# Node stage of a graph kernel: 1/degree row by a broadcast DMA, gates in three banks, heads added one by one

**Trace summary.** One profiled execution on the slowest core, in us unless ns is written; L12 is line 12 of the kernel. 1 busy time (PEld: TensorE's weight loads), 2 busy tenths in 40 slices (PEclk: granted clock), 3 DMA queues, 4 the chain that ended last, 5 costly groups with the idle time before them and its releaser, 6 DMA issues. The chain is left out here.

```text
span 3128.8 us, 44495 instructions
## 1 busy us (share of the span) xinstructions
PE 1872.7 (60%) x12429; PEld 1422.4 (45%) x12429; DVE 1752.5 (56%) x5731; ACT 535.4 (17%) x1466; POOL 1992.7 (64%) x2002
## 2 busy tenths in 40 slices
PE   6210000424444444429999999999984566666666
PEld 5210000323444443325566567777753455455555
DVE  6987666433333333346666765666456666666664
ACT  1000000100000000012223223322211222222221
POOL 0277777767777777767665655666201777777774
PEclk9999999999999999999999999999955778777787
DMA  4622222010000000012121111112100111111111
GB/s 145 208 78 78 79 88 68 4 36 15 15 15 15 15 14 14 15 45 47 44 55 43 45 42 43 43 43 55 31 8 9 17 18 18 18 17 17 18 18 15
DMA packets 111352, 125.74 MB, mean 40 GB/s; under 512 B 56587, under 2 KB 86586, under 8 KB 111163
## 3 DMA queue, kind: packets, MB, share of 16 engines
q1 hardware_dynamic: 47796, 87.51, 9.1%
q0 software_dynamic: 62944, 36.28, 7.8%
q10 hardware_dynamic: 548, 1.29, 0.1%
HBM read 99.76 MB, written 27.73 MB: 41 GB/s over the span
## 5 line engine op out<-in xcount | busy, mean ns | idle before, releaser
L1242 POOL DMA_INDIRECT mid_rows<-h1rows,next_index x525 | 530.3, 1010 | 319.1 <-issue 165.8
L1896 POOL DMA_INDIRECT last_rows<-node,next_index x525 | 518.8, 988 | 295.4 <-issue 291.7
L899 POOL DMA_INDIRECT drows<-load,posd x525 | 527.7, 1005 | 168.3 <-issue 159.5
L443 POOL DMA_INDIRECT slots<-rec,srow x392 | 399.3, 1019 | 255.3 <-issue 255.3
L1317 PE MATMUL mid_bank<-mid_sums,w 125*64 125x126 f32 x3200 | 456.8, 470 | 7.4 <-ACT mid_sums L1280 7.4
L1958 PE MATMUL last_bank<-last_mixed,last_bas 128*125 128x192 f32 x1050 | 296.2, 458 | 243.4 <-DVEq L2038 243.4
L959 PE MATMUL send_bank<-oh,bas 128*126 128x6 f32 x1050 | 227.3, 356 | 314.8 <-DVE bas L1035 314.8
L1958 PEld LDWEIGHTS last_bank<-last_mixed,last_bas 128*125 128x125 f32 x1050 | 263.4, 275 | 274.4 <-issue 245.9
L1306 PE MATMUL mid_bank<-mid_mixed,mid_bas 128*125 128x384 f32 x1050 | 353.1, 492 | 53.3 <-DVEq L1411 53.3
L1317 PEld LDWEIGHTS mid_bank<-mid_sums,w 125*64 125x64 f32 x3200 | 320.5, 164 | 137.3 <-ACT mid_sums L1280 15.4
L959 PEld LDWEIGHTS send_bank<-oh,bas 128*126 128x126 f32 x1050 | 225.8, 336 | 332.4 <-issue 331.1
(11 more groups left out here) (303 smaller groups left out, 2265.7 us busy)
## 6 DMA issues: line engine op xcount, KB each, us to landing
blkrow<-key_rows SPq DMA_DIRECT2D x28, 896.0 KB, 8.0
drow<-drows SPq DMA_DIRECT2D x26, 798.0 KB
lorow<-key_rows SPq DMA_DIRECT2D x28, 525.0 KB, 9.7
drows<-empty_d SPq DMA_DIRECT2D x1, 10773.0 KB, 55.9
drows<-load,posd POOLq DMA_INDIRECT x525, 2.2
mid_rows<-h1rows,next_index POOLq DMA_INDIRECT x525, 2.6
last_rows<-node,next_index POOLq DMA_INDIRECT x525, 2.5
slots<-rec,srow POOLq DMA_INDIRECT x392
```

The source lines that it names most:

```text
L443: nc.gpsimd.indirect_dma_start(slots_dram[:, :], bass.IndirectOffsetOnAxis(ap=srow[h][:, t:t + 1], axis=0), rec[h][:, t, :], None, bounds_ ...
L899: nc.gpsimd.indirect_dma_start(drows_dram[:, :], bass.IndirectOffsetOnAxis(ap=posd[g][:, b:b + 1], axis=0), load[g][:, b, :], None, bounds ...
L1242: nc.gpsimd.indirect_dma_start(rows[g][:, b, :], None, h1_dram[:, :], bass.IndirectOffsetOnAxis(ap=t.index[g][:, b:b + 1], axis=0)).then_i ...
L1896: nc.gpsimd.indirect_dma_start(rows[g][:, b, :], None, node3_dram[:, :], bass.IndirectOffsetOnAxis(ap=t.index[g][:, b:b + 1], axis=0)).the ...
```

**Timings so far.**

| what | value |
|---|---|
| median of three runs | 3128.52 us (3128.14 to 3130.15) |
| profiled execution: its own time, its span | 3130.76 us, 3128.8 us |
| whole span, busy | TensorE 60%, VectorE 56%, ScalarE 17%, GpSimd 64% |
| 2278.6 to 2287.0 us (start of the node stage) | TensorE 7.67 us, VectorE 1.15 us, ScalarE 1.41 us busy |
| 2287.0 to 2372.0 us (loop over the groups) | TensorE 74.63 us, VectorE 55.26 us, ScalarE 11.50 us busy; granted clock 0.54 |
| gate matmuls (L1664), 25 chunks | 51.0 us busy |
| indirect DMA queue (q0), whole span | 62944 packets, 7.8% of 16 engines' span |

**Computes.**

```python
# attention and GRU
alpha = ee / denom[dst]
agg = segment_sum(feat[src] * alpha[:, :, None], dst, N)
gi = agg.reshape(N, H * F) @ W_ih.T + b_ih        # sum over the 4 heads
gh = h @ W_hh.T + b_hh
r = sigmoid(i_r + h_r); z = sigmoid(i_z + h_z); n = tanh(i_n + r * h_n)
...
# node network
h = elu(segment_sum(msg, row) / max(deg, 1)[:, None] + stn2_b)
h = elu(h @ stn3_w + stn3_b)
t = h @ stn4_w + stn4_b
```

**Modification.** The row of 1/degree, which TensorE spread over 64 partitions by products with the identity, is stored to DRAM at the start of the middle stage and read back at the start of the node stage by two broadcast DMAs. The gates use three PSUM banks instead of two. ScalarE scales the first head into `gi`, and VectorE adds the three others one by one, where it multiplied all four at once and then reduced over the heads. The reciprocals of a chunk (`share`) are taken one chunk ahead.

```diff
 # middle stage, SyncE
+            sp.dma_start(inv_dram.rearrange("(c p) -> p c", p=CN), k.inv_deg[:, :],
+                         allow_slow_non_contiguous=True).then_inc(inv_out, 16)
             load_drows(0)
...
 # node stage, SyncE
+            for c0, c1 in ((0, 8), (8, NC)):
+                sp.dma_start(inv_row[:, c0 * CN:c1 * CN], inv_dram[c0 * CN:c1 * CN].rearrange("(o n) -> o n", o=1)
+                             .to_broadcast([HID, (c1 - c0) * CN])).then_inc(node3_out, 16)
+                sp.wait_ge(node3_out, 16)
             sp.dma_start(k.slot[:, :, :].rearrange("p b w -> p (b w)"),
...
 # node stage, ScalarE
-            def row_out(q):
...
-                nc.scalar.copy(inv_row[:, q % 2, 0:width(q)], bank[7][0:HID, 0:width(q)]).then_inc(inv_row_set, 1)
+            def first_head(c):
+
+                act.wait_ge(rden_set, c + 1)
+                nc.scalar.mul(gi[:, c, :], gate_bank[c % NGATE][0:CN, 0:G3], rden[:, c % NGATE, 0:1]).then_inc(head_set, 1)
 
             act.wait_ge(first_in, 16)
             first_indices(nc, k)
-            row_out(0)
...
+            first_head(0)
+            first_head(1)
+            for q in range(NQ):
+                act.wait_ge(v_neg, q + 1)
+                nc.scalar.activation(e[:, q % 2, 0:width(q)], e[:, q % 2, 0:width(q)], ACT.Exp).then_inc(v_exp, 1)
                 if q >= 1:
...
+                first_head(2 * q + 2)
+                first_head(2 * q + 3)
...
 # node stage, TensorE
-        gate_bank = (bank[0], bank[1])
+        gate_bank = (bank[0], bank[1], bank[7])
...
             def add_halves(q):
 
-                if q >= 1:
-                    pe.wait_ge(inv_row_set, q)
-                for c in range(width(q) // CN):
-                    nc.tensor.matmul(bank[7][0:HID, c * CN:(c + 1) * CN],
-                                            k.inv_deg[:, 4 * q + c:4 * q + c + 1].to_broadcast([CN, HID]),
-                                            k.ident[0:CN, 0:CN], start=True, stop=True)
...
+            gates(2)
             for q in range(NQ):
-                gates(2 * q + 2)
+                gates(2 * q + 3)
                 layer3(q)
                 if q + 2 < NQ:
                     add_halves(q + 2)
-                gates(2 * q + 3)
+                gates(2 * q + 4)
...
 # node stage, VectorE
+            def share(c):
+
+                ps = gate_bank[c % NGATE][0:CN, 0:HEADS * HW].rearrange("n (h g) -> n h g", h=HEADS)
+                dve.wait_ge(gi_done, c + 1)
+                link(nc.vector.tensor_scalar(rden[:, c % NGATE, :], ps[:, :, G3:HW].rearrange("n h o -> n (h o)"), 1e-30,
+                                             None, ALU.max))
+                link(nc.vector.reciprocal(rden[:, c % NGATE, :], rden[:, c % NGATE, :]))
+                dve.sem_inc(rden_set, 1)
+
             def gates_out(c):
 
...
-                link(nc.vector.tensor_tensor(gih[c % 2][:, :, :], ps[:, :, 0:G3],
-                                             rden[:, c % 2, :].unsqueeze(2).to_broadcast([CN, HEADS, G3]), ALU.mult))
+                dve.wait_ge(head_set, c + 1)
+                for h in range(1, HEADS):
+                    link(nc.vector.scalar_tensor_tensor(gi[:, c, :], gate_bank[c % NGATE][0:CN, h * HW:h * HW + G3],
+                                                        rden[:, c % NGATE, h:h + 1], gi[:, c, :], ALU.mult, ALU.add))
                 dve.sem_inc(gi_out, 1)
-                link(nc.vector.tensor_reduce(gi[:, c, :], gih[c % 2][:, :, :].rearrange("n h g -> n g h"), AX_X, ALU.add))
...
             for q in range(NQ):
                 elu2(q)
                 if q + 1 < NQ:
                     average(q + 1)
+                share(2 * q + 3)
                 gates_out(2 * q + 2)
                 if q >= 1:
                     elu3(q - 1)
+                share(2 * q + 4)
                 gates_out(2 * q + 3)
                 bias3(q)
```

More of the change, by code:

```diff
@@ L1117, in mix_blocks, with build_mid @@
     return last
-def build_mid(nc, a, k, slots_dram, drows_dram, h1_dram, acc, gacc):
+def build_mid(nc, a, k, slots_dram, drows_dram, h1_dram, inv_dram, acc, gacc):
     with ExitStack() as ctx:
@@ L1161, in build_mid @@
         init_step = sem("mid_init_step")
-        tail_step = sem("mid_tail_step")
         drow_in = sem("drow_in")
@@ L1177, in build_mid @@
         gacc_set = sem("gacc_set")
+        inv_out = sem("inv_out")
         gacc_clear = sem("gacc_clear")
@@ L1229, in _ @@
             sp.nop(nofuse=True)
+            sp.wait_ge(inv_out, 16)
         @block.gpsimd
@@ L1541, in _ @@
                 section_and_sums(i + pairs, i, False)
-            link, count = links(dve, tail_step)
+            link, count = links(dve, init_step, 4)
             add_sums(halves, link)
@@ L1550, in _, with build_nodes @@
             add_sums(halves + 1, link)
-def build_nodes(nc, a, k, acc, gacc, slots_dram, node3_dram):
+def build_nodes(nc, a, k, inv_dram, acc, gacc, slots_dram, node3_dram):
     with ExitStack() as ctx:
@@ L1561, in sem @@
             return ctx.enter_context(nc.semaphore(name))
-        rden = sb("n_rden", [CN, 2, HEADS])
-        gih = [sb(f"n_gih{i}", [CN, HEADS, G3]) for i in range(2)]
+        NGATE = 3
+        rden = sb("n_rden", [CN, NGATE, HEADS])
         gi = sb("n_gi", [CN, NC, G3])
@@ L1570, in build_nodes @@
         e3 = sb("n_e3", [HID, 2, QW])
-        inv_row = sb("inv_row", [HID, 2, QW])
+        inv_row = sb("inv_row", [HID, NC * CN])
         nn = sb("n_n", [CN, NC, FEAT])
@@ L1590, in build_nodes @@
         act_out = sem("act_out")
-        inv_row_set = sem("inv_row_set")
+        rden_set = sem("rden_set")
+        head_set = sem("head_set")
         halves_done = sem("halves_done")
@@ L1600, in build_nodes @@
         shift_done = sem("n_shift_done")
-        mlp_step = sem("mlp_step")
         node3_set = sem("node3_set")
@@ L1616, in _ @@
             sp.wait_ge(w_in, 32)
+            sp.wait_ge(node3_out, 32)
             sp.wait_ge(node3_set, 2)
             sp.dma_start(rows_of(node3_dram, NROW), node3[:, :, :]).then_inc(node3_out, 16)
-            sp.wait_ge(node3_out, 16)
+            sp.wait_ge(node3_out, 48)
         @block.gpsimd
@@ L1629, in apply @@
                 nc.scalar.activation(ap, ap, function).then_inc(act_out, 1)
-            def row_out(q):
-                act.wait_ge(halves_done, q + 1)
-                if q >= 2:
-                    act.wait_ge(v_neg, q - 1)
-                nc.scalar.copy(inv_row[:, q % 2, 0:width(q)], bank[7][0:HID, 0:width(q)]).then_inc(inv_row_set, 1)
+            def first_head(c):
+                act.wait_ge(rden_set, c + 1)
+                nc.scalar.mul(gi[:, c, :], gate_bank[c % NGATE][0:CN, 0:G3], rden[:, c % NGATE, 0:1]).then_inc(head_set, 1)
             act.wait_ge(first_in, 16)
             first_indices(nc, k)
-            row_out(0)
[L1641 to L1646, removed]
+            first_head(0)
[3 more added lines that the diff above has]
+                nc.scalar.activation(e[:, q % 2, 0:width(q)], e[:, q % 2, 0:width(q)], ACT.Exp).then_inc(v_exp, 1)
                 if q >= 1:
@@ L1650, in _ @@
                                          ACT.Exp).then_inc(y_exp, 1)
+                first_head(2 * q + 2)
+                first_head(2 * q + 3)
+            act.wait_ge(y_neg, NQ)
+            nc.scalar.activation(e3[:, (NQ - 1) % 2, 0:width(NQ - 1)], e3[:, (NQ - 1) % 2, 0:width(NQ - 1)],
+                                 ACT.Exp).then_inc(y_exp, 1)
+            for c in range(2 * NQ + 2, NC):
+                first_head(c)
             apply(1, gi[:, :, 0:2 * FEAT], ACT.Sigmoid)
@@ L1659, in gates @@
             def gates(c):
-                if c >= 2:
-                    pe.wait_ge(gi_out, c - 1)
+                if c >= NGATE:
+                    pe.wait_ge(gi_out, c - (NGATE - 1))
                 for h in range(HEADS):
                     last = nc.tensor.matmul(
-                        gate_bank[c % 2][0:CN, h * HW:(h + 1) * HW],
+                        gate_bank[c % NGATE][0:CN, h * HW:(h + 1) * HW],
                         gacc[:, c, :].rearrange("f (n h) -> f n h", h=HEADS)[:, :, h], k.wc[:, h, :], start=True, stop=True)
@@ L1707, in _ @@
                     add_halves(q + 2)
-                gates(2 * q + 3)
+                gates(2 * q + 4)
                 if q >= 1:
                     layer4(q - 1)
-            gates(2 * NQ + 2)
+            gates(2 * NQ + 3)
             layer4(NQ - 1)
-            for c in range(2 * NQ + 3, NC):
+            for c in range(2 * NQ + 4, NC):
                 gates(c)
@@ L1718, in _ @@
             link, count = links(dve, n_step)
-            def gates_out(c):
[L1722 to L1726, removed]
-                link(nc.vector.tensor_tensor(gih[c % 2][:, :, :], ps[:, :, 0:G3],
-                                             rden[:, c % 2, :].unsqueeze(2).to_broadcast([CN, HEADS, G3]), ALU.mult))
+            def share(c):
[5 more added lines that the diff above has]
```

(25 more changed lines are left out.)

**Predicted.** It took the node stage's loop between TensorE and VectorE as the bound: 14 us saved there, less 1.5 us at the start and 2.5 us for the store, gives -10 us, 3118 us, 8 times in 10 between 3107 and 3129 us.

**Effect.** New time over old: 0.9964, so close to no change.

The kernel after took 3116.85 us (median of 6 runs, 3113.94 to 3119.90), the kernel before 3129.19 us beside it (6 runs, 3127.57 to 3132.67). The ratio is 0.9964, with a 95% interval from 0.9954 to 0.9974: faster by 0.36%. The profiled execution took 3117.8 us, with a span of 3116.1 us. On another occasion the same kernel took 3118.65 us beside 3130.42 us, ratio 0.9967 (0.9955 to 0.9979).

What follows compares the result with a forecast made beforehand.

Steps and rivals of the forecast that it cites:

- The loop bounds the stage, and the row products lie in it: Node stage, loop over 25 chunks: claimed the change acts there, with the row products' 12.3 us all inside the loop.
- a ring between TensorE and VectorE: Node stage: layer 3, row products, halves, gate matmuls, then VectorE's work releasing layer 3; one group of four chunks per 11.52 us.
- 1.9 us for each full period: Node stage loop: row products leave TensorE, 50 passes for 12.3 us, about 1.9 us in each full group.
- 0.65 us less of VectorE's work for each chunk: VectorE's gates: three adds at 0.85 us replace product and reduction, 0.65 us less per chunk; one chunk per group counts.
- 9.5 us: Node stage loop: the period of a full group after the change; 4 periods save 9 us.
- The start: Start of the node stage: ScalarE's first head waits for the slot load, now behind two broadcasts, about 1.5 us lost.
- The tail and the short periods: End of the node stage: tail begins a chunk further on, about 3.5 us saved; the shorter last two periods save 1.5 us.
- The store: Middle stage start: 3150 pieces of 4 bytes, 12 us, mostly hidden; gathers share the engines, 2.5 us lost.
- The forecast of -10 us: Whole kernel: the sum of the gains and losses, -10 us, giving 3118 us.

**Why the prediction was right in sum, and which steps were not.**

**The loop bounds the stage, and the row products lie in it: shown.** The prediction read the groups of four chunks as a ring between TensorE and VectorE, in which every microsecond of the row products counts (these are TensorE's products with the identity that spread the row of 1/degree over 64 partitions). The main cause of the measured gain is that these products left TensorE. With the broadcast row alone, and the gates as before, the node stage took 95.65 us, the same as with the whole change, against 106.62 us before. With the products put back into the changed kernel, read by nobody, it took 102.71 us again. This is the stage, from one trace of each; the whole kernel with the row alone took 3124.5 us beside 3132.25 us before, a gain of 7.8 us, with half of its runs in a group some 9 us above the others. How the gain of the whole kernel divides between the two halves of the change these runs don't settle.

**The size of that term: 1.9 us for each full period was a little too much.** The row alone brought the four full periods from 47.02 to 40.97 us, 1.5 us each, and putting the products back cost (46.01 - 40.05) / 4, again 1.5 us. But the granted clock differed. With the products, two of the four periods had a mean clock of 0.65 and took 11.52 and 11.69 us before; the two at 0.50, the lower level, took 11.90 and 11.91 us. Without them all four stood at 0.50. Between periods at 0.50 the row alone gave 11.90 - 10.22 and 11.91 - 10.23 us, and the products put back cost 11.66 - 9.98 and 11.73 - 10.04 us: 1.7 us each. The 1.9 us were the duration of a set of products, and the next matmul starts 1.73 us after the set's start (2307.20 and 2308.93 us in the trace before). So at an equal clock the cost is near the time from start to start, and the higher clock in two periods with the products makes the mean gain look smaller.

**The step that failed: 0.65 us less of VectorE's work for each chunk.** The prediction priced the three adds at 0.85 us, from an add of 126 elements with 0.284 us, and counted only the gap that the old product and reduction had. The adds of 96 elements took 0.318 us each, 1.02 us for three, with gaps of 0.16 us before and behind them. From the reciprocal to the bias it was 1.57 us before and 1.33 us after: 0.24 us gained and not 0.65. In the ring it was worth 0.17 to 0.24 us: the second to fourth period took 10.22, 10.22 and 10.23 us with the row alone and 9.98, 10.05 and 10.04 us with the whole change. So the period came to 10.0 us and not to 9.5 us, and the four full periods gave 7.0 us and not 9. Nor do 9.5 us and 9 us follow from the two terms: 1.9 and 0.65 us off the 11.52 us shown would leave 9.0 us.

**The start: 1.5 us of loss forecast, 1.4 us of gain measured.** The loss was there and was larger: ScalarE's first head waits for the slot load behind the two broadcasts. These loads held SyncE for 3.9 us, and the slots were there 9.0 us after the stage's start, before it was 2.0 us. The row alone, which doesn't need that head, began layer 3 after 10.69 us where the whole change needs 13.80 us. But two sets of products leave the start as well, which the prediction forgot; with the row alone the start fell by 4.5 us.

**The tail and the short periods: 3.5 and 1.5 us forecast, 1.85 and 0.76 us measured.** The gates running one chunk ahead on three banks did shorten the tail, since the row alone kept its 27.27 us and the whole change has 25.42 us. It was worth one chunk, not more: the gate matmuls that end TensorE's loop are eight chunks before and seven after, 1.79 us shorter. With the new gates on two banks, and the products still there, the tail was 27.00 us. Those last gate matmuls in the timelines of the kernel before, then of the kernel after:

```profile
2367.13 15.49 PE L1664 MATMUL n_bank<-wc,gacc 33*126 33x97 f32 x64
```

```profile
2355.66 13.70 PE L1675 MATMUL n_bank<-wc,gacc 33*126 33x97 f32 x56
```

**The store: 2.5 us forecast, none found in the whole change.** It delayed the first gathered rows by 5.5 us, as feared, and the first section made that up. With the store moved to the end of the middle stage the kernel took 3119.19 us, against 3118.65 us beside it with the store in place. What the prediction didn't see is that the delay brings a small sum of VectorE closer to a memset of GpSimd. In one trace, of the kernel with the products put back, the two met and the sum took 11.22 us instead of 0.29 us. How often that happens stays open.

The forecast of -10 us was 12.5 us gained in the node stage and 2.5 us lost outside. Measured were 10.97 us gained in the stage, and nothing lost outside that can be told from spread; the medians differ by 12.3 us. So the sum was near by luck, because too large a gain and too large a loss offset each other. Half of the change, the new gates, is worth nothing in the stage beyond spread: what they gave in the periods and the tail (3.11 us) they lost at the start (3.11 us).

**What to carry to other kernels.**

Where two engines hand work to each other in a ring, write the ring down, with start-to-start times: only what lies in it counts, and an operation there costs its start-to-start time (here 1.7 us), not its duration (1.9 us). Price a small operation by its nearest row with its own operands and gaps, since the gaps between linked operations are as large as what a new form may save. When work goes to an idle engine, see what that engine waits for at the stage's start, since the new dependence brings that wait into the chain; here it cost 3.11 us.

**What the runs showed of the hardware.**

An operation of VectorE was held while GpSimd worked. In the kernel with the row products put back `pen`, a sum of 128 x 252 elements with a constant, took 11.22 us, from 1404.39 to 1415.61 us, where GpSimd's memset of 10.62 us ran, from 1404.85 to 1415.47 us; in the six other traces, where it ended ahead of the memset, it took 0.29 us. VectorE's products of two tensors weren't held: in the kernel after three of 3.36 to 3.37 us for seven were measured at the start of the middle stage, and the third, at 1402.33 us, lay inside such a memset (1400.31 us, 10.61 us long). Nor was a smaller sum with a constant, `mid_pos` of 128 x 63 elements: it took 0.23 us inside that memset, at 1409.72 us, and the same outside one in the kernel before, at 1413.74 us.

The Trainium skill, in "SBUF — State Buffer", section "Who interferes with whom", says that VectorE and GpSimd share a pair of SBUF ports as an exclusive lock, that a tensor_scalar in a two-port mode contends for it, that a tensor_tensor contends only with a GpSimd operation that reads, and that of two contenders the first to issue has the pair for its whole instruction while the other fully blocks. The trace agrees on the tensor_tensor, with 3.37 us, and on the full block, with 11.22 us. As to the order it doesn't settle the matter: `pen` is recorded as starting 0.46 us ahead of the memset, while GpSimd was still issuing a gather (1403.90 to 1404.85 us). That the memset held it is read from the two ends, 0.14 us apart, and which mode either sum ran in was not shown.

TensorE's granted clock in the profiled execution of the kernel after, in tenths of full speed over 40 slices of the span:

```profile
PEclk9999999985555555559999999999955787788777
```

From the tenth to the eighteenth slice, the send stage, it stood at the lower of its two levels, 0.50 from 700 to 1375 us, where the kernel before had 1.00; the mean over the run was 0.812. Yet that stage ended no later: the first gather of the middle stage came at 1373.22 us, and at 1375.70 us before. The stage's matmuls weren't recorded as longer either (353 ns each, 356 ns before), and TensorE waited 314.8 us for VectorE in both. Two runs of the kernel after with this mean clock (0.812 and 0.813) took 3117.8 and 3115.9 us, the four others, with 0.924 to 0.927, 3113.94 to 3119.90 us. In this stage the higher clock bought nothing that these runs can measure.
